# A decoder block with two attentions: fill order, seam, context transposes, value order and feed-forward order

### What is the reference?

```python
def _attention(x, cond, wq, wk, wv, wo, bo):
    q = (x @ wq).reshape(B, Sq, N_HEADS, D_HEAD)
    k = (cond @ wk).reshape(B, Sk, N_HEADS, D_HEAD)
    v = (cond @ wv).reshape(B, Sk, N_HEADS, D_HEAD)
    attn = jax.nn.softmax(jnp.einsum('bqhd,bkhd->bhqk', q, k) * scale, axis=-1)
    out = jnp.einsum('bhqk,bkhd->bqhd', attn, v).reshape(B, Sq, N_HEADS * D_HEAD)
    return out @ wo + bo
h = _layernorm(x, g1, b1)
x = _attention(h, h, wq1, wk1, wv1, wo1, bo1) + x
h = _layernorm(x, g2, b2)
x = _attention(h, cond, wq2, wk2, wv2, wo2, bo2) + x
h = _layernorm(x, g3, b3)
a, gate = jnp.split(h @ w_ff1 + b_ff1, 2, axis=-1)
ff = a * jax.nn.gelu(gate, approximate=False) @ w_ff2 + b_ff2
return ff + x
```

### Which lines change?

The two fills of transposed wv (`wt1` 4 and 5) and the third and fourth fill of a (`a1` 2 and 3) go behind the first queries and maxima, into other banks, and the second loads of weights are issued accordingly. At the seam the cross queries and the first three score tiles go ahead of the last self outputs. The context's transposes go one at a time through the outputs' bank at tiles 5, 7, 9 and 11, with semaphores of their own, and the maxima of that pair are spread over tiles 1 to 12. The values take the two products with p_hi first. In the feed-forward a Gelu on one column comes before the first copies, the statistics and rows of chunks 2 and 3 go between the gated products of chunks 0 and 1, and GpSimd adds the last two biases after the last norm.

```diff
@@ start
-            return [q[0], q[1], ("mx", (p[0], range(2))), q[2], ("mx", (p[1], range(2))), q[3],
-                    ("mx", (p[2], range(2))), ("mx", (p[3], range(1)))]
+            return [q[0], q[1], ("mx", (p[0], range(2))), q[2], ("mx", (p[1], range(2))), q[3],
+                    ("mx", (p[2], range(2))), ("mx", (p[3], range(1))), ("wt1", 4), ("a1", 2), ("a1", 3)]
@@ plan
                 if first and pr.hp == 0:
                     steps[0] += [("b", 0), ("b", 1)]
-                    steps[1] += [("b", 2), ("b", 3)]
+                    steps[1].append(("wt1", 5))
+                if first and pr.hp == 1:
+                    steps[0] += [("b", 2), ("b", 3)]
...
-            n0, n1 = (1, 9) if prep else (1, CT)
+            n0, n1 = 1, CT
...
                 for k in range(4):
-                    steps[9 + k].append(("prep", range(k, k + 1)))
+                    steps[5 + 2 * k].append(("prep", k))
...
+        WT_PS = (s_ps[0], s_ps[1], s_ps[2], s_ps[0], u_ps, o_ps)
+        A_PS = (m_ps, mx_ps[0], o_ps, mx_ps[1])
@@ scalar, attention
-                if st is CROSS:
-                    scale_out(S["self"], B * NP_ - 1)
                 for what, arg in start(st):
...
                 for pr, t in first_tiles(st, LEAD_ACT):
                     exponentials(pr, t)
+                if st is CROSS:
+                    scale_out(S["self"], B * NP_ - 1)
                 pairs(act, st, body)
+                u_copy(B * NP_ - 1, (NP_ - 1) % 2)
                 if st is SELF:
                     scale_out(s, B * NP_ - 2)
-                u_copy(B * NP_ - 1, (NP_ - 1) % 2)
...
+            act.wait_ge(consts, 5)
+            nc.scalar.activation(gelu_probe[:], zeros[:, 0, :], ACT.Gelu)
@@ vector, feed_forward
-                gated(0)
-                ln_rows(FFN, chunk_tiles(2), 2, 0)
-                gated(1)
-                low(2)
-
                 add_batch(CROSS, B - 1)
                 dve.wait_ge(S["cross"]["batch_added"], B)
-                ln_stats(FFN, chunk_tiles(3), 3, 1)
-                ln_rows(FFN, chunk_tiles(3), 3, 1)
+                rows2, rows3 = chunk_tiles(2), chunk_tiles(3)
+                gated(0, [lambda: ln_sums(FFN, rows3, 1, range(0, 2)),
+                          lambda: ln_sums(FFN, rows3, 1, range(2, 4)),
+                          lambda: ln_variances(FFN, rows3, 3, 1),
+                          lambda: ln_rows(FFN, rows2, 2, 0, range(0, 2))])
+                gated(1, [lambda: ln_rows(FFN, rows2, 2, 0, range(2, 4)),
+                          lambda: ln_rows(FFN, rows3, 3, 1, range(0, 2)),
+                          lambda: ln_rows(FFN, rows3, 3, 1, range(2, 4))])
+                low(2)
@@ gpsimd
-                if c == 0:
+                if c == 2:
                     power(FFN, 3, 1, 4)
-                pool.wait_ge(FFN["z_made"], c + 1)
+                pool.wait_ge(FFN["z_made"], c + 1 if c < 2 else 4)
@@ tensor, values
-                    pe.wait_ge(s["plo_done"], pr.g * st.nt + t + 1)
+                    pe.wait_ge(s["exp_done"], pr.g * st.nt + t + 1)
...
-                    three(u_ps[0:st.drows, :], vh, vl, p_hi[0:kr, k, :], p_lo[0:kr, k, :],
-                          t == 0, t == st.nt - 1).then_inc(s["pv_done"], 1)
+                    dst = u_ps[0:st.drows, :]
+                    mm(dst, vh, p_hi[0:kr, k, :], start=t == 0, stop=False)
+                    mm(dst, vl, p_hi[0:kr, k, :], start=False, stop=False)
+                    pe.wait_ge(s["plo_done"], pr.g * st.nt + t + 1)
+                    mm(dst, vh, p_lo[0:kr, k, :], start=False, stop=t == st.nt - 1).then_inc(s["pv_done"], 1)
@@ tensor, attention
                 if st is SELF:
-                    pe.wait_ge(w_dve, dve_count(9))
+                    pe.wait_ge(a_lo_done, 2)
                 else:
-                    outputs(SELF, B * NP_ - 1, NP_ - 1, B * NP_)
                     pe.wait_ge(S["self"]["exp_done"], B * NP_ * QT)
...
                 for pr, t in first_tiles(st, LEAD_PE):
                     scores(pr, t)
+                if st is CROSS:
+                    outputs(SELF, B * NP_ - 1, NP_ - 1, B * NP_)
+                    pe.wait_ge(s["qlo_done"], 2)
                 pairs(pe, st, body)
```

More of the change, by code:

```diff
@@ L78, with __init__ @@
 class Stage:
-    def __init__(self, name, nt, krows, drows, qrows, ahead, nq, mx_groups, mx_per_batch, ring):
+    def __init__(self, name, nt, krows, drows, qrows, ahead, nq, mx_groups, ring):
         self.name = name
@@ L131, in build @@
     assert MX0[-1] + MXW[-1] == sh.SK + sh.SK % 2
-    SELF = Stage("self", QT, [P] * QT, P, P, 4, 4, 2, 0, [0, 1, 2, 0, 1, 2, 0, 1])
-    CROSS = Stage("cross", CT, [P] * (CT - 1) + [sh.CLAST], DC + 1, DC, 2, 4, 16, 4,
+    SELF = Stage("self", QT, [P] * QT, P, P, 4, 4, 2, [0, 1, 2, 0, 1, 2, 0, 1])
+    CROSS = Stage("cross", CT, [P] * (CT - 1) + [sh.CLAST], DC + 1, DC, 2, 4, 16,
                   [t % NSB for t in range(CT)] + [(t + 1) % NSB for t in range(CT)])
@@ L372, in build @@
         CGROUPS = [range(0, 4), range(4, 8), range(8, 12), range(12, CT)]
-        NW = 10
-        ACT_FILLS = (1, 3, 5)
-        Z_AFTER = 7
+        ACT_FILLS = (1, 3, 4)
         def by_act(fill):
             return fill in ACT_FILLS
[L384 to L390, removed]
         def width(n):
@@ L471, in mrows @@
             if st is SELF:
+                sp.wait_ge(w_ready, 6)
+                sp.dma_start(raw[0:DC, 2, :], w["wv2"]).then_inc(w_in[2], 16)
                 sp.wait_ge(b_made, 4)
@@ L488, in _ @@
             load_context(sp, 0)
-            sp.wait_ge(w_ready, 6)
-            for i, n in enumerate(("wq2", "wk2", "wv2")):
+            for i, n in enumerate(("wq2", "wk2")):
+                sp.wait_ge(w_ready, 2 * i + 2)
                 sp.dma_start(raw[0:w[n].shape[0], i, :], w[n]).then_inc(w_in[i], 16)
@@ L609, in copy, with context_group, wt_copy, a_high @@
                 return nc.scalar.activation(dst, src, ACT.Copy)
-            def context_groups(groups, b, kp, banks=mx_ps):
+            def context_group(n, b, kp, bank):
                 s = S["cross"]
[L614 to L631, removed]
+                act.wait_ge(s["ctx_ready"], b * 4 + n + 1)
+                cols = slice(CGROUPS[n][0] * P, CGROUPS[n][0] * P + width(n))
+                copy(ct_hi[0:DC, kp, cols], bank[0:DC, 0:width(n)]).then_inc(s["chi_done"], 1)
+            def wt_copy(i):
+                if by_act(i):
+                    m, k = i // 2, i % 2
+                    act.wait_ge(w_ready, i + 1)
+                    copy(wt[:, m, 4 * k:4 * k + 4, :], bank_view(WT_PS[i], P)).then_inc(w_act, 1)
+            def a_high(i):
+                act.wait_ge(a_ready, i + 1)
+                copy(a_heads(a_hi, i, P), bank_view(A_PS[i], P)).then_inc(a_hi_done, 1)
             def wt2_copy(i):
@@ L745, in _ @@
             act.dma_start(bff1[:], w["b_ff1"].rearrange("(c p) -> p c", p=P)).then_inc(bias_in, 16)
-            weights({Z_AFTER: [lambda: z_parts(SELF, 0, 0, prep_ps)]})
+            for i in range(4):
+                wt_copy(i)
+            z_parts(SELF, 0, 0, prep_ps)
+            for i in range(2):
+                a_high(i)
             attention(SELF)
             attention(CROSS)
+            act.wait_ge(consts, 5)
+            nc.scalar.activation(gelu_probe[:], zeros[:, 0, :], ACT.Gelu)
             for k in range(2):
@@ L777, in _, with context_group @@
             v = nc.vector
-            def context_groups(groups, b, kp, banks=mx_ps):
+            def context_group(n, b, kp, bank):
                 s = S["cross"]
[L782 to L806, removed]
+                dve.wait_ge(s["chi_done"], b * 4 + n + 1)
@@ new lines, in context_group, with wt_copy @@
+                cols = slice(CGROUPS[n][0] * P, CGROUPS[n][0] * P + width(n))
+                i = v.tensor_tensor(out=ct_lo[0:DC, kp, cols], in0=bank[0:DC, 0:width(n)],
+                                    in1=ct_hi[0:DC, kp, cols].bitcast(F32), op=ALU.subtract)
+                if n == len(CGROUPS) - 1:
+                    i = v.tensor_copy(ct_hi[0:DC, kp, sh.SK:sh.SK + 1], bank[0:DC, width(n) - 1:width(n)])
+                i.then_inc(s["ctx_read"], 1)
+            def wt_copy(i):
+                if not by_act(i):
+                    m, k = i // 2, i % 2
+                    dve.wait_ge(w_ready, i + 1)
+                    v.tensor_copy(wt[:, m, 4 * k:4 * k + 4, :], bank_view(WT_PS[i], P)).then_inc(w_dve, 1)
@@ L808, in wt2_copy, with a_low @@
+            def a_low(i):
+                dve.wait_ge(a_hi_done, i + 1)
+                v.tensor_tensor(out=a_heads(a_lo, i, P), in0=bank_view(A_PS[i], P),
+                                in1=a_heads(a_hi, i, P).bitcast(F32), op=ALU.subtract).then_inc(a_lo_done, 1)
             def wt2_copy(i):
@@ L850, in ln_stats, with ln_sums, ln_variances @@
             def ln_stats(s, tiles, c, k):
+                ln_sums(s, tiles, k, range(len(tiles)))
+                ln_variances(s, tiles, c, k)
```

(112 more changed lines are left out.)

96 lines of the change are left out of this document (34 added, 62 removed).

### What does the profiler show before the change?

One profiled execution on the slowest core, in us unless ns is written; L12 is line 12 of the kernel. 1 busy time (PEld: TensorE's weight loads), 2 busy tenths in 40 slices (PEclk: granted clock), 3 DMA queues, 4 the chain that ended last, 5 costly groups with the idle time before them and its releaser, 6 DMA issues.

```text
span 1913.1 us, 32400 instructions
## 1 busy us (share of the span) xinstructions
PE 1875.7 (98%) x9436; PEld 1522.3 (80%) x9436; DVE 1469.8 (77%) x2902; ACT 1327.5 (69%) x2783; POOL 286.9 (15%) x327
## 2 busy tenths in 40 slices
PE   7999999899999999999999999999999999999998
PEld 6888888778787777777777778777887878777776
DVE  4777777678878787878787878787878788777764
ACT  3788888666676776676666666766776776776772
POOL 1333333300100010001000100010001011101011
PEclk8999999999999999999999999999999999999999
DMA  4000000010000000000000000000000000000000
GB/s 122 2 2 1 0 0 1 1 30 1 1 5 10 1 1 14 1 1 1 15 1 1 2 14 1 1 1 15 1 1 1 14 1 1 1 1 1 1 1 22
DMA packets 97006, 14.17 MB, mean 7 GB/s; under 512 B 88976, under 2 KB 96016, under 8 KB 96848
## 3 DMA queue, kind: packets, MB, share of 16 engines
q1 hardware_dynamic: 94240, 11.90, 4.2%
q10 hardware_dynamic: 2608, 0.34, 0.1%
HBM read 10.89 MB, written 1.05 MB: 6 GB/s over the span
## 4 chain that ended last, share of the span: by engine, by line
PE 94%; DVE 3%; issue 1%; DMA 1%; ACT 1%; SPq 0%; DVEq 0%; POOL 0%; ACTq 0%
PE bank L1088 13%; PE bank L1089 13%; PE bank L1090 13%; PE bank L1305 11%; PE bank L1306 11%; PE bank L1307 11%; PE bank L1278 10%; PE bank L1238 6%; PE bank L1274 2%; DVE mxp L937 1%; DVE p_lo L956 1%; PE bank L1103 1%; PE bank L1450 1%; PE bank L1123 0%; DMA q_hi<-negm 0%
## 5 line engine op out<-in xcount | busy, mean ns | idle before, releaser
L691 ACT ACTIVATE p<-bank 128x512 f32<-128x512 f32 (+1 forms) x960 | 581.3, 606 | 304.6 <-PE bank L1307 304.1
L937 DVE TENSOR_REDUCE mxp<-bank 128x1 f32<-128x400 f32 (+1 forms) x1024 | 559.0, 570 | 191.2 <-PE bank L1278 171.8
L956 DVE TENSOR_TENSOR p_lo<-p,p_hi 128x512 fp32r<-128x512 f32 (+1 forms) x960 | 688.2, 717 | 22.4 <-ACT p_hi L692 15.4
L692 ACT ACTIVATE p_hi<-bank 128x512 fp32r<-128x512 f32 (+1 forms) x960 | 580.5, 605 | 0.0
L1088 PE MATMUL bank<-p_hi,cn_hi 128*97 128x512 f32 (+1 forms) x832 | 338.1, 406 | 0.8 <-DVE p_lo L956 0.8
L1305 PE MATMUL bank<-q_hi,ct_hi 97*128 97x512 f32 (+1 forms) x832 | 331.9, 399 | 5.4 <-ACT p_hi L692 4.5
L1306 PE MATMUL bank<-q_lo,ct_hi 96*128 96x512 f32 (+1 forms) x832 | 331.8, 399 | 0.0
L1307 PE MATMUL bank<-q_hi,ct_lo 96*128 96x512 f32 (+1 forms) x832 | 330.1, 397 | 0.0
L1090 PE MATMUL bank<-p_hi,cn_lo 128*97 128x512 f32 (+1 forms) x832 | 328.1, 394 | 0.0
L1089 PE MATMUL bank<-p_lo,cn_hi 128*97 128x512 f32 (+1 forms) x832 | 327.9, 394 | 0.0
L1278 PE MATMUL bank<-ct_hi,q_hi 96*128 96x400 f32 (+1 forms) x1024 | 311.6, 349 | 5.8 <-DVE mxp L937 5.1
(11 more groups left out here) (113 smaller groups left out, 1949.1 us busy)
## 6 DMA issues: line engine op xcount, KB each, us to landing
q_hi<-negm SPq DMA_DIRECT2D x512, 0.5 KB, 2.0
craw<-in_ctx SPq DMA_DIRECT2D x8, 576.0 KB
raw<-in_L_xattn_wq SPq DMA_DIRECT2D x2, 512.0 KB, 4.9
wo<-in_L_xattn_wo SPq DMA_DIRECT2D x2, 512.0 KB, 9.0
out<-xs SPq DMA_DIRECT2D x4, 256.0 KB, 2.3
xs<-in_x SPq DMA_DIRECT2D x1, 896.0 KB, 16.1
raw<-in_L_xattn_wk SPq DMA_DIRECT2D x1, 512.0 KB, 6.5
raw<-in_L_xattn_wv SPq DMA_DIRECT2D x1, 512.0 KB, 7.9
```

What stands on the lines that cost most here:

```text
L691: nc.scalar.activation(p_32[0:kr, k, :], s_ps[bank][0:kr, :], ACT.Exp, scale=SCALE)
L692: nc.scalar.activation(p_hi[0:kr, k, :], s_ps[bank][0:kr, :], ACT.Exp, scale=SCALE).then_inc(s["exp_done"], 1)
L937: v.tensor_reduce(mxp[:, k, n // 4, n % 4:n % 4 + 1], mx[n % len(mx)][:, 0:MXW[n % 4]], AX.X, ALU.max).then_inc(s["mx_read"], 1)
L956: v.tensor_tensor(out=p_lo[0:kr, k, :], in0=p_32[0:kr, k, :], in1=p_hi[0:kr, k, :].bitcast(F32), op=ALU.subtract).then_inc(s["plo_done"], 1)
```

### What were the times without the change?

| | us |
|---|---|
| median of 3 runs | 1914.97 |
| lowest, highest | 1914.57, 1915.70 |
| the profiled execution | 1914.93 |
| its span | 1913.1 |
| TensorE busy | 1875.7 (98%) |
| VectorE busy | 1469.8 (77%) |
| ScalarE busy | 1327.5 (69%) |
| GpSimd busy | 286.9 (15%) |

### Faster or slower?

Run time went down by 0.99%.

| | before | after |
|---|---|---|
| median, us | 1915.34 (4 runs) | 1897.86 (4 runs) |
| lowest, highest, us | 1914.57, 1919.13 | 1894.28, 1902.82 |
| profiled execution, its span, us | 1914.93, 1913.1 | 1894.28, 1892.5 |
| TensorE busy in the span, us | 1875.7 | 1860.3 |

The medians are 17.5 us apart. The ratio of the runs is 0.9901 with a 95% interval of 0.9873 to 0.9929. The profiled execution of the changed kernel is the fastest of its four, so the two traces are 20.6 us apart.

The account below looks back on a forecast made before the run. TensorE, busy 98% of the span with no product removed, was taken as the bound, so only idle time and low clock could be won; 2.5 + 4.5 + 3.5 + 0.5 + 6.5 = 17.5 us gave 1898 us, range 1890 to 1906 us.

Parts of the forecast that it names:

- Start: Before the first query product: queries some 4.5 us earlier, less 2 us charged for the moved work; gain 2.5 us.
- Seam: Between self- and cross-attention: waits of 1.99 and 1.55 us and low clock shrink to one short wait; gain 4.5 us.
- Context transposes: Between the seams: maxima spread over twelve tiles instead of eight win back 3.5 of 3.8 us that TensorE lost.
- Last pair: At the last pair of heads: the later wait for p_lo wins about 0.5 us.
- Feed-forward: Two feed-forward waits, 1.57 and 3.58 us, and about 1.8 us of low clock behind the second; gain 6.5 us.
- the table load: In the first feed-forward wait of 1.57 us: a load of 1.28 us, now issued earlier; within the 6.5 us gain.
- The other side: Strongest way to a slower kernel: second waits on 960 value tiles, 25 ns each, cost 24 us, ending at 1921 us.

### Why was the prediction right, and where its sum was off?

The main cause of the 17.5 us is that TensorE, busy for 98% of the time, lost waits at the start, at the seam of the two attentions and in the feed-forward, and with them most of the time at 1.2 GHz that stood in these stages. In the two traces these three stages became 14.9 us shorter: with the same number of products TensorE was idle for 5.8 us less and busy for 9.1 us less. The kernel before had about 20 us of low clock in them, the changed one none in its trace but for the last 1.4 us. (Stages are measured between ScalarE's copies of u, the sum of a pair's values, which both kernels have.) The cross-attention gave 5.0 us more. Putting back one part at a time made its stage longer by 3.4 us for the start, 7.2 us for the seam, 4.2 us for the feed-forward, 2.3 us for the context's transposes and 1.4 us for the order of the values: 18.5 us together, with the low clock that each profile had.

The forecast, 1898 us with a range of 1890 to 1906 us, had the main mechanism right: idle time and low clock at the places it named. That its sum came out at 17.5 us as well is luck: its terms were off by up to 2.5 us each, the errors cancelled, and four executions of the changed kernel lie 8.5 us apart. Its first sentence was also too narrow. It held that with 98% busy and no product taken out only idle time and low clock can be won, yet about 3 us came out of busy time at the full clock, from products placed elsewhere.

- **Start, forecast 2.5 us, 5.0 us in the traces.** The step took the queries 4.5 us forward and charged 2 us for the work moved behind them. That charge was too high for what was measured: with the start put back alone the first query came 3.8 us later and the stage ended 3.4 us later (0.5 us of both is a later begin of TensorE), so the moved work cost 0.4 us, and 1.1 us against a profile of the new order with as much low clock. What it costs at a full clock throughout no run shows. In the old order TensorE waits for the row of maxima ahead of its scores (1.97 us with the start put back alone); in the new one moved products stand ahead of the scores and no wait is left. The other 1.6 us go with the clock: the kernel before had 10.2 us at the low clock in this stage, the old order put back alone 3.4 us.
- **Seam, forecast 4.5 us, 5.65 us in the traces.** Right in kind: waits of 1.99 and 1.55 us, for the copy of u and ahead of the cross queries, became one of 0.50 us, and idle time fell by 3.0 us. With the old order alone put back both returned to the hundredth, with 6.8 us of low clock from the first of them on, as in the kernel before, and 3.4 us more ahead of them, and the stage took 7.2 us more. The low clock behind the waits was priced too low: 2.6 us of busy time against the 1.5 us that the forecast of 4.5 us leaves for it.
- **Context transposes, forecast 3.5 us, 2.3 us.** This term was mis-sized, and its reading was wrong: it took the 3.8 us that TensorE waited for maxima as what would vanish. That wait rose to 5.7 us, and the gain of 0.33 us on each of seven pairs came within busy time (25.20 to 24.68 us in one such pair, most of it in the maxima).
- **Last pair, forecast 0.5 us, 0.5 us.** The value order gives it (18.36 us without it, 17.87 us with it). Spread over the other cross pairs it gives another 0.9 us that was not forecast.
- **Feed-forward, forecast 6.5 us, 4.2 us.** The wait of 3.58 us behind the slow norm went, as said, and the low clock behind it in this trace. But two of six profiles with the new order have 3.4 us of low clock behind another wait there, and took 1.5 us longer for it. The step that failed is that of the table load: the two waits of 5.15 us together were to go almost whole, and 3.33 us of waiting are there now. The load of 1.28 us was moved ahead of the copies that feed the first product, and TensorE waits 1.17 us there now, 0.28 us before; no run puts the load back alone, but the first of these copies starts 2.0 us behind the start of the last copy of u instead of 0.9 us. And the wait of 1.57 us in which the load lay before became 2.16 us, since VectorE now adds the last batch there, 1.47 us long while GpSimd adds the bias. With GpSimd's sums moved away the addition took 0.42 us, the wait 1.1 us, and the end came 1.1 us sooner. The Trainium skill (ScalarE: Activation LUTs, What ACT_TABLE_LOAD costs) gives about 1283 ns for such a load, and the trace agrees with 1.28 us; the drain of about 1380 ns that it adds does not show, since the next activation starts 1.3 us behind the start of the load. The Trainium skill (GPSIMD Engine Reference, 1. Specifications) also says that GpSimd shares its SBUF interfaces with VectorE, with contention where a VectorE instruction has two SBUF inputs; the trace agrees, 1.47 against 0.42 us for a sum of two SBUF tensors.
- **The other side, 1921 us by an assumed 25 ns for the second wait on each of 960 value tiles.** It did not come: pairs of 13 tiles with and without the second wait took 22.73 and 22.76 us.
- **Not forecast.** A further 1.7 us of the traces' difference stands at one pair near 1315 us, where the kernel before ran 3.4 us at the low clock behind a wait at the loop's end. The wait is in both kernels (about 2.3 us, twice), and only the clock differed. The change does not own these 1.7 us: of the six kernels made from the changed one, four had 3.4 or 6.8 us of low clock at that same wait, and all six had 3.4 us behind the loop's other wait near 928 us.

How the 17.5 us of the medians divide between waits and clock was not measured. That the clock's part is not chance shows in the executions: the changed kernel's four took 1894.28, 1896.21, 1899.51 and 1902.82 us at mean granted clocks of 1.0, 0.998, 0.997 and 0.996, while fourteen executions of the kernel before, run beside the kernels with one part put back, had 0.991 to 0.995. An estimate: 0.001 of mean clock went with 2.1 us between the ends of those four and with about 1.4 us between the ends of those fourteen (about 1919.0 us at 0.991, 1913.3 us at 0.995). With 0.993 or 0.994 before and 0.9975 after, 5 to 10 us of the 17.5 us are then the clock's, and the rest is fewer waits and products placed better. It also fits that the profiled execution, at 1.0, lies below the median; where the low stretches of the other three lay was not recorded.

### What carries over to other kernels?

When one engine is busy nearly all the time, price a wait with the stretch at a low clock that may follow it, and products moved behind a wait at what is left of them once that wait is filled. Moving an instruction off one wait is a gain only if the place where it lands has slack: behind the early table load and behind VectorE's earlier sum TensorE waits now, 1.17 and 2.16 us. Compare two traces between marks that both have, since a low clock in one of them, met by chance, is as large as the smaller parts of a change.

### What did the runs show of the hardware?

A wait of TensorE of 2.1 to 2.7 us at a loop's end is followed at times by a half-rate clock of 3.4 or 6.8 us and at times by none, in the same place of nearly the same kernels. Such a stretch of 3.4 us made its pair 1.4 to 2.0 us longer. One kernel's four times lie 8.5 us apart (1894.28 to 1902.82 us), the longer the lower the mean granted clock (1.0 to 0.996).

VectorE's sum of two SBUF tensors took 1.47 us beside GpSimd's additions and 0.42 us without them. In the kernel before, four rows of the norm took 4.03 us beside GpSimd's bias sums and 1.11 us where it stood idle. Whether VectorE slowed or waited is not shown by these times.
